# Even tiles first, kernel rows split at once, and the first group's parts formed in the first stage

**Trace summary.** The page is one execution under the profiler, slowest core; times in us unless marked ns, Lnnn a source line. Parts: engine busy times, 40 slices in busy tenths (PEclk is TensorE's granted clock), DMA queues, the critical chain, the costliest instruction groups (busy, mean ns, idle before and its releaser), DMA issues. The chain is left out here.

```text
span 640.6 us, 8550 instructions; the slowest of 8 cores (634.2 to 640.6 us)
## 1 busy us (share of the span) xinstructions
PE 562.8 (88%) x3238; PEld 379.8 (59%) x3238; DVE 543.9 (85%) x808; ACT 268.9 (42%) x295; POOL 259.6 (41%) x168
## 2 busy tenths in 40 slices
PE   1586599999999999997999988999999799879975
PEld 1353488888888888884567533444444355556642
DVE  2498899999999999997986289999797998999932
ACT  2384232232232322312433111144556498999940
POOL 0168686665766766712111000066568602002100
PEclk9899699999999999997999899998999589999977
DMA  7736365868776857643004200000000200000000
GB/s 206 236 99 137 131 74 92 102 104 89 106 94 95 102 91 100 103 53 82 1 2 100 81 1 1 1 1 1 0 2 2 65 2 2 2 2 1 3 17 16
DMA packets 23906, 38.37 MB, mean 60 GB/s; under 512 B 3541, under 2 KB 8149, under 8 KB 23866
## 3 DMA queue, kind: packets, MB, share of 16 engines
q1 hardware_dynamic: 23866, 37.83, 32.8%
HBM read 37.14 MB, written 0.69 MB: 59 GB/s over the span
## 5 line engine op out<-in xcount | busy, mean ns | idle before, releaser
L515 POOL TENSOR_TENSOR sb_region_c<-sb_region_a,sb_region_b 128x2048 f32<-128x2048 f32 x31 | 116.4, 3754 | 54.2 <-DVE sb_kv_low L613 53.4
L597 PE MATMUL psum<-sb_kv_high,sb_windows_high 128*128 128x512 f32 x320 | 125.7, 393 | 9.0 <-DVE sb_kv_low L613 9.0
L904 PE MATMUL psum<-sb_region_d,sb_region_b 128*128 128x512 f32 x256 | 126.6, 620 | 3.3 <-DVE sb_work L1211 3.3
L551 ACT CAST sb_kv_high<-sb_region_c 128x2048 fp32r<-128x2048 f32 (+1 forms) x35 | 61.5, 1761 | 159.6 <-PE psum L597 147.6
L597 PE MATMUL psum<-sb_kv_low,sb_windows_high 128*128 128x512 f32 x320 | 125.4, 392 | 0.0
L597 PE MATMUL psum<-sb_kv_high,sb_windows_low 128*128 128x512 f32 x320 | 125.4, 392 | 0.0
L1676 DVE TENSOR_SCALAR_CACHE_REDUCE sb_work<-psum,sb_small 128x1024 f32<-128x1024 f32 x64 | 79.6, 1274 | 1.0 <-ACT sb_region_b L1932 0.6
L613 DVE TENSOR_TENSOR sb_kv_low<-sb_region_c,sb_kv_high 128x1792 fp32r<-128x1792 f32 (+1 forms) x34 | 76.9, 2262 | 2.0 <-ACT sb_kv_high L551 1.9
L597 PEld LDWEIGHTS psum<-sb_kv_high,sb_windows_high 128*128 128x128 f32 x320 | 60.7, 190 | 23.1 <-issue 10.2
L649 DVE TENSOR_TENSOR sb_region_c<-psum,sb_turned_ctx 128x2048 f32<-128x2048 f32 x31 | 71.1, 2292 | 2.9
L654 DVE TENSOR_REDUCE sb_region_a<-sb_region_c 128x256 f32<-128x2048 f32 x31 | 70.5, 2273 | 0.0
(11 more groups left out here) (227 smaller groups left out, 837.1 us busy)
## 6 DMA issues: line engine op xcount, KB each, us to landing
sb_windows_high<-k_parts SPq DMA_DIRECT2D x32, 256.0 KB, 5.0
sb_windows_low<-k_parts SPq DMA_DIRECT2D x32, 256.0 KB, 6.2
sb_x<-x SPq DMA_DIRECT2D x4, 1024.0 KB, 13.1
sb_region_c<-ctx SPq DMA_DIRECT2D x16, 256.0 KB, 5.8
sb_turned_ctx<-ctx_turned SPq DMA_DIRECT2D x32, 128.0 KB, 3.3
sb_region_d<-L_xattn_Wkv SPq DMA_DIRECT2D x1, 2048.0 KB, 9.4
sb_keys<-L_ffn_weight SPq DMA_DIRECT2D x1, 1024.0 KB, 6.6
sb_x<-L_ffn_expert_w SPq DMA_DIRECT2D x1, 1024.0 KB
```

Of the source, the lines that this page charges most:

```text
L515: return engine.tensor_tensor(four(m.kv[:, g % 2, :])[:, cbs], v[:, cbs, g, :].unsqueeze(2).to_broadcast(shape), c[:, cbs, g, :].unsqueeze ...
L551: nc.scalar.copy(m.kv_high[:, u, lo * WIDE:hi * WIDE], m.kv[:, u, lo * WIDE:hi * WIDE]).then_inc(kv_high, 1)
L597: last = nc.tensor.matmul(m.psum[:, NC * u + lc, :], weights, rows[:, u, chunk], start=(mc == 0 and n == 0), stop=(mc == lc and n == len(p ...
L904: last = nc.tensor.matmul(out[:, u, :], cT[:, c, t, :], m.w_kv[:, c, column:column + D], start=(c == 0), stop=(c == NC - 1 and n < NT))
```

**Starting point.**

- time, median of 3 runs: 641.94 us (641.52 to 643.64)
- profiled execution: 642.36 us, span 640.6 us on core 5, the slowest
- spans of the 8 cores: 634.2 to 640.6 us
- busy in the whole span: PE 562.8, DVE 543.9, ACT 268.9, POOL 259.6 us
- 19.5 to 29.1 us: DVE busy 4.76 us, ACT 0.04, POOL 3.14; DMA share 0.90, 274 GB/s
- 29.1 to 58.0 us: DVE busy 25.51 us, ACT 22.80, POOL 18.71; DMA share 0.54, 125 GB/s
- 58.0 to 72.0 us: PE busy 3.75 us, DVE 11.81, POOL 9.07; granted clock 0.77
- 88.0 to 104.0 us: PE busy 16.00 us, DVE 15.73; granted clock 1.00

**Task.**

```
def long_conv(v, k, bias, x1, x2, heads):         # v = layernorm(x), x1 = x2 = ctx
    kv = vr[:, :, :, None, :] * x2r[:, :, None, :, :]
    y = irfft(rfft(kv, n=2L) * rfft(k, n=2L))[..., :L]     # causal convolution with k
    y = y + kv * skip
    return einsum('bhijl,bhil->bhjl', y, x1r)

x = x + tanh(g_xattn[0]) * long_conv(layernorm(x), k, fside, ctx, ctx, 8)
x = x + tanh(g_ffn[0])   * experts_of_chosen_tokens(layernorm(x))
x = x + tanh(g_xattn[1]) * quantised_attention(layernorm(x), ctx, Wq, Wkv, Wp)
x = x + tanh(g_ffn[1])   * ternary_linear(layernorm(x))
```

**Modification.** Order of the first stage, and where group 0's parts are formed.

The 16 tiles go in the order 0, 2, ..., 14, 1, 3, ..., 15, in every step of the first stage. The rows of k are loaded second, copied by ScalarE ahead of its first transposed tile, and their low part is taken by VectorE between the statistics of the first two groups; these statistics no longer wait for the gates. VectorE forms the products of group 0 in one operation behind the eleventh tile's skip product, in a buffer of region d; ScalarE copies their high part two tiles later, and VectorE takes the low part ahead of the last two skip gates. The second stage begins with group 0's matmuls, and GpSimd forms the products of groups 1 and 2 at once. The weights of keys and values, which go to region d too, are loaded in four pieces of 512 KB at groups 4, 8, 12 and 16 in place of one of 2048 KB at the start of the second stage.

```diff
 # load_and_transpose
+    TILES = [*range(0, NT, NQ), *range(1, NT, NQ)]
+    FIRST_AT = NT // 2 + 2
...
             sp.dma_start(m.ident[:], io["identity"]).then_inc(ident_loaded, 16)
+            sp.dma_start(m.k_rows, io["k_reversed"]).then_inc(k_loaded, 16)
             load_x(0)
...
             load_x(2)
             load_x(3)
-            sp.dma_start(m.k_rows, io["k_reversed"]).then_inc(k_loaded, 16)
...
+            def first_products():
+                dve.wait_ge(cT_taken, NT // 2)
+                dve.wait_ge(xT_taken, NT // 2)
+                shape = [P, CB, GW, GW]
+                nc.vector.tensor_tensor(m.first_kv.rearrange("p (cb j i) -> p cb j i", cb=CB, i=GW),
+                                        by_group(m.vT)[:, :, 0, :].unsqueeze(2).to_broadcast(shape),
+                                        by_group(m.cT)[:, :, 0, :].unsqueeze(3).to_broadcast(shape), ALU.mult).then_inc(first_ready, 1)
+            def first_low():
+                dve.wait_ge(first_high, 1)
+                nc.vector.tensor_tensor(m.kv_low[:, 0, :], m.first_kv, m.kv_high[:, 0, :].bitcast(F32), ALU.subtract).then_inc(m.first_parts, 1)
+            moments(0)
+            dve.wait_ge(k_high_ready, 1)
+            nc.vector.tensor_tensor(m.k_parts_of_rows[1], m.k_rows, m.k_parts_of_rows[0].bitcast(F32), ALU.subtract).then_inc(k_low_ready, 1)
+            moments(1)
             dve.wait_ge(gates_loaded, 16 * len(gating))
             dve.wait_ge(gates_ready, 1)
-            moments(0)
-            moments(1)
             for g in range(GROUPS):
                 for t in range(GROUP * g, GROUP * (g + 1)):
                     skip_product(t)
                     if t >= 2:
                         skip_gate(t - 2)
-                    if t == 2:
-                        dve.wait_ge(k_high_ready, 1)
-                        nc.vector.tensor_tensor(m.k_parts_of_rows[1], m.k_rows, m.k_parts_of_rows[0].bitcast(F32), ALU.subtract).then_inc(k_low_ready, 1)
+                    if t == FIRST_AT:
+                        first_products()
                 if g + 2 < GROUPS:
                     moments(g + 2)
+            first_low()
             for t in range(NT - 2, NT):
                 skip_gate(t)
...
             nc.scalar.copy(m.identb[:], m.ident[:]).then_inc(ident_copied, 1)
+            act.wait_ge(k_loaded, 16)
+            nc.scalar.copy(m.k_parts_of_rows[0], m.k_rows).then_inc(k_high_ready, 1)
...
             for t in range(NT):
-                if t == 1:
-                    act.wait_ge(k_loaded, 16)
-                    nc.scalar.copy(m.k_parts_of_rows[0], m.k_rows).then_inc(k_high_ready, 1)
+                if t == FIRST_AT + 2:
+                    act.wait_ge(first_ready, 1)
+                    nc.scalar.copy(m.kv_high[:, 0, :], m.first_kv).then_inc(first_high, 1)
 # convolve
-            sp.dma_start(m.w_kv, io["L1_xattn_Wkv"].rearrange("(c p) n -> p c n", p=P)).then_inc(m.w_kv_loaded, 16)
             for g in range(2, NG):
                 sp.wait_ge(gated, g - 1)
+                if g % GROUP == 0 and g <= GROUP * NC:
+                    c = g // GROUP - 1
+                    sp.dma_start(m.w_kv[:, c, :], io["L1_xattn_Wkv"][c * P:(c + 1) * P, :]).then_inc(m.w_kv_loaded, 16)
...
             form(1)
-            for g in range(NG):
+            form(2)
+            for g in range(1, NG):
                 split_last(g)
                 if g + 2 < NG:
                     form(g + 2)
...
                 for lc in range(NC):
+                    if g == 0:
+                        pe.wait_ge(m.first_parts, 1)
...
-            start()
             split(1)
```

More of the change, by code:

```diff
@@ L107, in allocate @@
     m.psum = ctx.enter_context(nc.psum_tensor("psum", [P, 8, 512], F32))
+    m.first_parts = ctx.enter_context(nc.semaphore("first_parts_ready"))
     m.w_kv_loaded = ctx.enter_context(nc.semaphore("w_kv_loaded"))
@@ L130, in allocate @@
     m.w_kv = d.rearrange("p (c n) -> p c n", c=NC)
+    m.first_kv = d[:, 2048:4096]
     m.k_rows, *m.k_parts_of_rows = (d[0:NG, i * ROW:(i + 1) * ROW] for i in range(3))
@@ L234, in load_and_transpose @@
     k_stored = sem("k_parts_stored")
+    first_ready = sem("first_products_ready")
+    first_high = sem("first_high")
     stats_done = sem("stats_done")
@@ L249, in load_and_transpose, with tiles_of @@
     skip_added = sem("skip_added")
+    TILES = [*range(0, NT, NQ), *range(1, NT, NQ)]
+    def tiles_of(g):
+        return slice(TILES[GROUP * g], TILES[GROUP * g + GROUP - 1] + 1, NQ)
     x_dram = io["x"].rearrange("b (s p) d -> p (b s) d", p=P)
@@ L278, in load_x, with load_c @@
             def load_x(g):
[L279 to L284, removed]
+                sp.dma_start(m.x[:, tiles_of(g), :], x_dram[:, tiles_of(g), :]).then_inc(x_loaded[g], 16)
+            def load_c(n):
+                u = n % C_BUFFERS
+                sp.dma_start(m.c_stage[:, u, :], c_dram[TILES[n]]).then_inc(c_loaded[u], 16)
             sp.dma_start(m.ident[:], io["identity"]).then_inc(ident_loaded, 16)
+            sp.dma_start(m.k_rows, io["k_reversed"]).then_inc(k_loaded, 16)
             load_x(0)
@@ L321, in moments @@
                 dve.wait_ge(x_loaded[g], 16)
[L322 to L328, removed]
+                for n in range(GROUP * g, GROUP * (g + 1)):
+                    nc.vector.bn_stats(m.stats[:, TILES[n], :], m.x[:, TILES[n], :]).then_inc(stats_done, 1)
+                for n in range(GROUP * g, GROUP * (g + 1)):
+                    dve.wait_ge(stats_done, n + 1)
+                    nc.vector.bn_aggr(m.mean_var[:, TILES[n], :], m.stats[:, TILES[n], :]).then_inc(ln_step, 1)
+                tiles = tiles_of(g)
                 dve.wait_ge(ln_step, (GROUP + 2) * (g + 1) - 2)
@@ L341, in skip_product @@
                     dve.wait_ge(skip_added, t - GROUP + 1)
-                nc.vector.scalar_tensor_tensor(m.skip_stage[:, u, :], m.xn_stage[:, u, :], m.skip_w[:, t % NQ:t % NQ + 1],
+                nc.vector.scalar_tensor_tensor(m.skip_stage[:, u, :], m.xn_stage[:, u, :], m.skip_w[:, TILES[t] % NQ:TILES[t] % NQ + 1],
                                                m.c_stage[:, t % C_BUFFERS, :], ALU.mult, ALU.mult).then_inc(skip_products, 1)
@@ L378, in deviations @@
                 pool.wait_ge(ln_step, (GROUP + 2) * (g + 1))
-                tiles = slice(GROUP * g, GROUP * (g + 1))
+                tiles = tiles_of(g)
                 nc.gpsimd.tensor_tensor(m.rstd[:, tiles, 0], m.var_eps[:, tiles], m.minus_half[:, tiles],
@@ L386, in skip_add @@
                 pool.wait_ge(skip_ready, t + 1)
-                nc.gpsimd.tensor_tensor(m.x[:, t, :], m.x[:, t, :], m.skip_stage[:, t % GROUP, :], ALU.add).then_inc(skip_added, 1)
+                nc.gpsimd.tensor_tensor(m.x[:, TILES[t], :], m.x[:, TILES[t], :], m.skip_stage[:, t % GROUP, :], ALU.add).then_inc(skip_added, 1)
             pool.wait_ge(consts_ready, 2)
@@ L462, in normalise @@
                     act.wait_ge(skip_products, t - GROUP + 1)
-                nc.scalar.activation(m.xn_stage[:, u, :], m.x[:, t, :], ACT.Identity, bias=m.shift[:, t:t + 1],
-                                     scale=m.rstd[:, t, :]).then_inc(xn_ready, 1)
+                nc.scalar.activation(m.xn_stage[:, u, :], m.x[:, TILES[t], :], ACT.Identity,
+                                     bias=m.shift[:, TILES[t]:TILES[t] + 1], scale=m.rstd[:, TILES[t], :]).then_inc(xn_ready, 1)
             def take(t, done, rowsT, bank, taken):
                 act.wait_ge(done, t + 1)
-                nc.scalar.copy(rowsT[:, :, t, :], ps[:, bank + t % TURNS, :].rearrange("p (c k) -> p c k", c=NC)).then_inc(taken, 1)
+                nc.scalar.copy(rowsT[:, :, TILES[t], :], ps[:, bank + t % TURNS, :].rearrange("p (c k) -> p c k", c=NC)).then_inc(taken, 1)
             for t in range(TURNS):
@@ L485, in convolve @@
 def convolve(nc, m, io, sem):
-    first_products = sem("first_products")
     products_ready = sem("products_ready")
@@ L506, in four @@
         return t.rearrange("p (cb j i) -> p cb j i", cb=CB, i=GW)
[L508 to L520, removed]
     with nc.Block() as block:
@@ L545, in _ @@
                     act.wait_ge(conv_done, g - 1)
[L546 to L551, removed]
+                act.wait_ge(products_ready, g)
+                nc.scalar.copy(m.kv_high[:, u, :], m.kv[:, u, :]).then_inc(kv_high, 1)
         @block.gpsimd
@@ L555, in form @@
             def form(g):
[L556 to L561, removed]
+                if g >= 3:
+                    pool.wait_ge(kv_low, g - 2)
+                    pool.wait_ge(kv_low_last, g - 2)
+                shape = [P, CB, GW, GW]
+                nc.gpsimd.tensor_tensor(four(m.kv[:, g % 2, :]), v[:, :, g, :].unsqueeze(2).to_broadcast(shape),
+                                        c[:, :, g, :].unsqueeze(3).to_broadcast(shape), ALU.mult).then_inc(products_ready, 1)
             def split_last(g):
                 u = g % 2
-                chunk = slice((NC - 1) * WIDE if g == 0 else SHARE, NC * WIDE)
```

(19 more changed lines are left out.)

**Outcome.** New time over old: 0.9961, so close to no change.

The changed kernel took 640.68 us (median of 20 runs), the kernel before 643.39 us (20 runs beside it). The ratio is 0.9961, with a 95% interval of 0.9946 to 0.9976: faster by 2.5 us (1.5 to 3.5) on a time of 643.4 us. The forecast was 7.5 us faster.

The account below looks back on a forecast made before the run. The prediction took the first stage to be held by the kernel rows' wait, then by x's third megabyte, and the convolution's start by unready parts: -6 + 4 - 5.5 = -7.5 us, giving 634.4 us, range 630 to 638.5.

Parts of the forecast that it names:

- the removed wait: First stage: ScalarE's 9.56 us wait for kernel rows goes; third group's statistics start at about 25 us, carried as -6 us.
- added work in the first stage: First stage: group 0's products (2.29 us), low part (2.26) and high-part copy (1.76) put 4 us on the path.
- second stage's start to first gate: Start of the convolution: with group 0's parts ready, matmuls and the first gate come 5.5 us earlier.
- moves nothing on the path: Convolution: loading the weights in four pieces costs nothing, 0 us, since they are used only after the convolution.
- a way to about 643.5 us: Both stages: late x, no chain gain; added 6.3 us all on path; only 5 us of start back; no chance given.

**Why the prediction was wrong: the removed wait was worth half of its term.**

The forecast was 634.4 us, 7.5 us below the 641.94 us that the kernel before took in three runs: -6 us for ScalarE's wait for the kernel rows, +4 us for work added to the first stage, -5.5 us at the second stage's start, and nothing for the weights in four pieces. Measured were 640.68 us, 2.5 us less than the kernel before beside it, which over 20 runs took 643.39 us, 1.4 us more than in those three. The direction was right and the size three times too large. The means of the eight cores in the two profiled executions, up to the last gate of the convolution (VectorE's operation that closes a group), divide it:

| term | forecast | measured |
|---|---|---|
| statistics of the first stage start earlier | -6 us | -3.2 us (fourth group, 41.2 to 38.0) |
| added work in the first stage | +4 us | +4.1 us (22.96 to 27.05) |
| second stage's start to first gate | -5.5 us | -5.5 us (15.2 to 9.6) |
| first to last gate | 0 | +0.9 us (204.6 to 205.5) |
| last gate | -7.5 us | -3.7 us (283.9 to 280.2) |

**The removed wait: the term that failed.** The prediction took it that, with ScalarE's 9.56 us gone, the third group's statistics would wait only for the third megabyte of x and start at about 25 us (6.9 us earlier by its own figures, carried as 6). They started at 28.2 us in the mean, 3.1 us earlier than before, and what followed moved by the same amount. This is the main cause of the measured outcome: of the 3.8 us that are missing at the last gate, 2.8 are here. Two things held the statistics instead. The second group's statistics waited for the second load of x until 19.1 us, 1.8 us later than before (17.4); why this load lands later is open. Behind them VectorE must, in its order, form skip products and close two skip gates before it comes to the third group, and the gates wait for TensorE's sum, which took 2.04 us on five of the eight cores and 1.10 to 1.25 us on the others: 7.4 to 10.0 us from the second group's statistics to the third's, 9.1 in the mean, and 19.1 and 9.1 are the 28.2. The third megabyte of x was not what bound: with only a quarter of it to load, in a kernel with the early rows and the even order, the third group began at 27.8 us, and with all of it at 26.9. No run changed VectorE's order, so this part is read from the timelines and not tried.

With the early kernel rows and the even order alone, without the first group's parts, the kernel took 0.9950 of the time before (0.9934 to 0.9967), 3.2 us less. There the third group began 4.5 us earlier, but a second wait took back half of it: on five cores TensorE waited for ctx, queued behind x, for up to 7.15 us. In the changed kernel it took nothing back: the fourth group's statistics came 9.8 us behind the third's on all eight cores, as before.

**The added work: the size was right, half of the way was not.** The three operations were priced at 6.3 us, from means that held shorter pieces (1.76 and 2.26 us for the copy and the low part); they took 2.28, 1.92 and 2.69 us, 6.9 in all. Of these, 4 us were put on the path. From the fourth group's statistics to the second stage it took 22.95 to 22.97 us on every core before and 27.04 to 27.06 us on every core after: 4.1 us. Half of it, 2.05 us, was there when GpSimd's last four additions began, behind VectorE's first products of 2.28 us. The other half the prediction saw in the last two gates, which the low part puts off and GpSimd's last additions wait for. But between these additions no wait stands: one of them took 3.31 us beside the low part, the other three 1.25 to 1.71 us, so that the four took 7.42 us and not 5.37. The Trainium skill's page "GPSIMD Engine Reference", section "Specifications", says that GpSimd shares its SBUF interfaces with VectorE and contends with VectorE's instructions of two SBUF inputs. The low part is such an instruction, and the 3.31 us beside it agree.

**The second stage's start: right in way and size.** With the parts ready, TensorE begins 0.2 us behind the stage's start, not 5.8 us. From GpSimd's first products, which mark that start, to the first gate it took 15.2 us before and 9.6 us after.

**The pieces and the convolution: the step "moves nothing on the path" was too bold.** Two neighbouring cores that ran within 0.02 us of each other took 208.3 and 208.4 us from first to last gate, against 204.6 us before; their largest single loss, 1.75 us at group 17, came when windows landed 11.3 us after their issue behind a piece of the weights. The mean of the cores lost 0.9 us here. With the weights loaded whole in the changed kernel, two cores 0.4 us apart still lost 1.4 and 2.0 us against the other four of the usual clock, so the pieces are not the only cause; that the losses are larger with them rests on one profile of each. The pieces alone, in the kernel before, cost 1.0 us (-0.3 to +2.3).

**What stays open.** The last gate came 3.7 us earlier and the time fell by 2.5 us; the time is that of the slowest of eight cores, and no run divides the difference. The first group's parts brought the first gate 2.3 us forward (74.7 against 77.0 us with the early rows alone), yet the times don't differ clearly (0.9961 against 0.9950, each against its own kernel before). Nor is the gain of the early rows the same everywhere: on another chip they showed no clear gain with less of x (0.9991, 0.9968 to 1.0014), nor with the weights in pieces (1.0004, 0.9983 to 1.0025), although the stage began as early there.

The range of 630 to 638.5 us missed by 2.2 us, of which 1.4 are the three runs that it was counted from. The prediction did name a way to about 643.5 us (by its own terms 643.2): no gain from the chain because x arrives late, and all of the added work on the path. About half of the gain was lost, but not by a late third megabyte of x.

**What to carry to other kernels.**

A long wait of one engine is an upper bound of what its removal gives: before it is carried to the end of a stage, go through the engine whose statistics, gates or copies the others wait for, operation by operation, and ask what each would wait for next (here VectorE: the second load of x, then its own work in order, with TensorE's sum in it). Work moved out of an idle start into a busy stage must be priced against both: here 5.5 us were saved and 4.1 us paid, and 2.05 of these on an engine that got no new work, since GpSimd was slowed by VectorE's. A transfer put in front of a regular stream takes its time from that stream's slack: here 11.3 us to land on a core that lost time, 8.9 on one that did not. Where the slowest of eight cores sets the time, the core with the least slack counts.

**What the runs showed of the hardware that was not expected.**

The same sum of TensorE, two matmuls with 512 columns, took 1.10 us on core 7 and 2.04 us on core 4 of the changed kernel, begun at 22.94 and 23.31 us behind idle times of 2.09 and 2.10 us, while the granted clock of the stretch from 19 to 24 us stood at 1.00 on both.

One of GpSimd's 128x512 additions took 3.31 us beside a VectorE subtract of two 128x2048 operands, and 1.26 us in the same place without it, on core 7 of the changed kernel and core 5 of the kernel before.

The largest losses to late windows came on pairs of neighbouring cores that ran nearly in step: 0.02 us apart in the changed kernel (208.4 us from first to last gate), 0.4 us with the whole load of the weights in it (206.1), 0.05 us with the early rows in the order 0 to 15 (205.3), but not with the early rows in the even order, where no pair was closer than 0.7 us (204.6). A pair 0.7 us apart did lose a little with less of x (205.2). That being in step is the cause was not tried.
